# The first image's pipeline in a two-layer convolution kernel: another order of tensor adds, POOL adds, constants and weight sums

**Profile.** The page is one execution under the profiler, slowest core; times in us unless marked ns, Lnnn a source line. Parts: engine busy times, 40 slices in busy tenths (PEclk is TensorE's granted clock), DMA queues, the critical chain, the costliest instruction groups (busy, mean ns, idle before and its releaser), DMA issues.

```text
span 2031.6 us, 32663 instructions
## 1 busy us (share of the span) xinstructions
PE 1975.5 (97%) x10862; PEld 966.8 (48%) x10862; DVE 1814.3 (89%) x2101; ACT 1241.6 (61%) x2120; POOL 1672.5 (82%) x795
## 2 busy tenths in 40 slices
PE   7969999999999999999999999999999999999999
PEld 4434444444444444444444444444444444444455
DVE  6889999898999989999998999989899998999866
ACT  6857575665757667575665757566575765745431
POOL 3689888888888888888888888888888888888861
PEclk8979999999999999999999999999999999999999
DMA  4100202002020200202002020200202011000001
GB/s 182 64 1 19 91 28 90 20 28 93 28 91 28 91 30 28 92 28 91 29 33 82 28 89 29 91 28 28 93 28 91 28 65 55 28 28 28 28 37 55
DMA packets 36151, 107.89 MB, mean 53 GB/s; under 512 B 2961, under 2 KB 30705, under 8 KB 31985
## 3 DMA queue, kind: packets, MB, share of 16 engines
q1 hardware_dynamic: 35952, 105.55, 13.5%
HBM read 54.16 MB, written 51.38 MB: 52 GB/s over the span
## 4 chain that ended last, share of the span: by engine, by line
PE 80%; DVE 10%; issue 6%; ACT 3%; POOL 0%; DMA 0%; SPq 0%; DVEq 0%; ACTq 0%; POOLq 0%
PE PS L1025 60%; PE PS L991 5%; PE PS L1006 4%; PE PS L980 4%; PE PS L1164 3%; DVE PROD L744 3%; PE PS L1050 3%; ACT JUNK_X L467 2%; DVE WZ L779 1%; DVE PROD L746 1%; DVE HL L787 1%; DVE T L772 1%; DVE PROD L748 1%; ACT PS L536 1%; DVE X L794 1%
## 5 line engine op out<-in xcount | busy, mean ns | idle before, releaser
L1025 PE MATMUL PS<-HL,CW 128*128 128x456 f16 (+1 forms) x7560 | 1547.1, 354 | 1.0
L438 POOL TENSOR_TENSOR X<-X,PROD 128x912 f32<-128x912 f32 x630 | 1337.4, 2123 | 87.5 <-POOL X L438 44.4
L1025 PEld LDWEIGHTS PS<-HL,CW 128*128 128x128 f16 x7560 | 708.9, 97 | 721.1 <-issue 75.1
L525 ACT ACTIVATE WH<-PS,B,MASK 96x456 f16<-96x456 f32 x336 | 243.5, 725 | 313.6 <-PE PS L991 311.2
L467 ACT ACTIVATE JUNK_X<-X 128x784 f16<-128x784 f32 (+1 forms) x464 | 411.1, 889 | 17.4 <-POOL X L438 10.5
L744 DVE TENSOR_TENSOR PROD<-PS,XN 128x2736 f32<-128x2736 f32 x112 | 336.6, 3005 | 57.2 <-PE PS L1006 39.2
L438 POOL TENSOR_TENSOR X<-PROD 128x912 f32<-128x912 f32 x105 | 223.4, 2128 | 158.1 <-DVE PROD L744 158.1
L751 DVE TENSOR_TENSOR PROD<-PS,XN 128x1824 f32<-128x1824 f32 x112 | 230.1, 2054 | 62.7 <-PE PS L1006 49.2
L514 ACT ACTIVATE T<-PS,BNF 64x228 f16<-64x228 f32 x224 | 120.2, 536 | 248.9 <-PE PS L980 245.8
L779 DVE SCALAR_TENSOR_TENSOR WZ<-PS,B,WH 96x456 f16<-96x456 f32 x336 | 228.3, 679 | 22.2 <-ACT WH L525 21.9
L746 DVE TENSOR_TENSOR PROD<-PS,XN 128x1824 f32<-128x1824 f32 x112 | 229.4, 2048 | 1.9 <-POOL X L438 1.9
(11 more groups left out here) (81 smaller groups left out, 1001.5 us busy)
## 6 DMA issues: line engine op xcount, KB each, us to landing
out_dram<-X SPq DMA_DIRECT2D x111, 448.0 KB, 2.9
X<-x_dram SPq DMA_DIRECT2D x30, 1568.0 KB, 9.8
X<-x_dram SPq DMA_DIRECT2D x4, 784.0 KB, 6.5
X<-conv_w_dram SPq DMA_DIRECT2D x1, 2304.0 KB, 12.0
out_dram<-X SPq DMA_DIRECT2D x2, 224.0 KB, 1.9
X<-w2t_dram SPq DMA_DIRECT2D x1, 144.0 KB, 7.1
SEL<-sel_dram SPq DMA_DIRECT2D x1, 72.0 KB, 6.5
GAVG<-group_avg_dram SPq DMA_DIRECT2D x1, 64.0 KB, 8.1
```

What stands on the lines that cost most here:

```text
L438: pool.tensor_tensor(acc, PROD[:, 0, :, :] if i == 1 else acc, PROD[:, k, :, :], ALU.add).then_inc(added, 2 if i == 1 else 1)
L525: act.activation(WH[:, buf, :], PS[0:TPT * WROWS, WTILE, 0:WIDE], ACT.Identity, bias=B2[:, 2, i:i + 1], scale=MASK[:, :]).then_inc(high_re ...
L1025: ins = pe.matmul(PS[:, CONV + o, rows], CW[:, t, k, P * o:P * (o + 1)], HL[:, h, t, tap_of(b, k)][:, rows], start=first, stop=last)
```

**Timings so far.**

| what | value |
|---|---|
| time, median of 3 runs | 2034.71 us (2033.47 to 2035.45) |
| profiled execution: time, span | 2033.39 us, 2031.6 us |
| busy share PE, DVE, ACT, POOL | 97%, 89%, 61%, 82% |
| chain that ended last: PE L1025 | 60% |
| PE busy in 160 to 180 us and in 180 to 200 us | 20.00 us and 20.00 us, clock 0.99 and 1.00 |
| PE busy in 130 to 140, 140 to 150 and 150 to 160 us | 4.01, 3.93 and 4.63 us, clock 0.50 |
| VectorE instructions of one tile of the first image | 3.01 + 0.79 + 0.69 + 2.04 + 1.15 + 0.69 + 2.06 + 1.10 + 0.68 = 12.21 us |

**Reference program.**

```python
x = x + involution(_gn(x))      # layer 0
x = x + binary_conv(_gn(x))     # layer 1, x is (16, 256, 56, 56)
# involution: t = relu(bn(w1 . x)); weight = w2 . t + b2, 9 taps for each of 16 groups and each pixel
#   out = sum over 9 taps of weight[group, tap, pixel] * x[channel, shifted pixel]
# binary_conv: 3x3, 256 to 256 channels, weights = mean|w| over each output channel * sign(w)
# _gn: group norm, mean and variance over 8 channels and all pixels of one image
```

**Modification.** On TensorE in a tile of the first image the adds of products 0 and 1 come after the next tile's first weight tile, product 2 comes after the third selection, and product 4 goes into the next tile's step. There are fewer filler matmuls (`keep_clock`). GpSimd starts on a tile once all of its products are there, adds 5 to 7 to product 8, and adds the sum of TensorE last. The weights' absolute values are summed by 4 GpSimd adds and then by 12 matmuls in the second image's first step, instead of 7 adds and 2 matmuls at the end of the first image. Signs move to later steps of ScalarE. Five constants are issued by ScalarE; the convolution weights and the second image are asked for once the first image has landed. Ahead of the first step, the first selection comes before the second weight tile.

```diff
-            for dst, src in ((GAVG...), (W1...), (BN...), (W2F...), (B2...), (SEL...), (HSC...), (MASK...), (IDENT, identity)):
+            for dst, src in ((B2[:, 0, :], b2_rows), (HSC[:, :], half_scale), (SEL[:, :, :], tap_sel), (IDENT, identity)):
                 sp.dma_start(dst, src).then_inc(consts_loaded, 16)
+            for loaded in first_loaded:
+                sp.wait_ge(loaded, 16)
             sp.dma_start(WRAW, conv_w).then_inc(convw_loaded, 16)
             load_image(x_dram[1], 1)
...
             def sum_block_early(g, acc):
-                pool.wait_ge(last_ready, g + 1)
-                for i, k in enumerate(POOL_TAPS):
+                pool.wait_ge(prod_done, (g + 1) * TAPS)
+                for i, k in enumerate(POOL_TAPS[:-1]):
...
+                    pool.tensor_tensor(LAST, LAST, PROD[:, k, :, :], ALU.add).then_inc(added, 1)
+                pool.wait_ge(added, g * SUMS + len(POOL_TAPS) - 1)
+                pool.wait_ge(last_ready, g + 1)
+                pool.tensor_tensor(acc, acc, LAST, ALU.add).then_inc(added, SUMS - len(POOL_TAPS) + 1)
...
+            for dst, src in ((GAVG[:, :], group_avg), (BN[:, :], bn), (W1[:, :, :], w1t), (W2F[:, :], w2t), (MASK[:, :], low_mask)):
+                act.dma_start(dst, src).then_inc(consts_loaded, 16)
             act.wait_ge(ones_ready, 1)
...
                 high(j, 2, (im.parity + j) % 2)
+                if j > 0:
+                    early_sum(j - 1, im.parity, j - 1)
+                high(g, 0, buf)
                 normalise(*norm_block(im, j))
...
-                early_sum(j, im.parity, j)
...
+            dve.wait_ge(squares_ready, PIECES)
+            channel_stats(0, 0)
             dve.wait_ge(consts_loaded, 16 * CONSTS)
...
             def sum_weights():
...
+                pieces = [sign_part(i).start + k * KT * P for i in (0, SIGN_PARTS - 1) for k in range(PART_TAPS)]
                 for o in range(KT):
-                    ins = pe.matmul(PS[:, UP, o:o + 1], WRAW[:, P * o:P * (o + 1)], ONES[:, :], start=True, stop=True)
+                    for begin in pieces:
+                        ins = pe.matmul(PS[:, UP, o:o + 1], WRAW[:, begin + P * o:begin + P * (o + 1)], ONES[:, :], ...)
...
             weight_tile(0, 0, 0)
+            broadcast(0, 0, 0)
             weight_tile(0, 1, 0)
...
                 weight_tile(g, 2, buf)
-                keep_clock(4)
+                if g > 0:
+                    add_products(g - 1, 4)
+                else:
+                    keep_clock(4)
                 broadcast(g, buf, 1)
-                add_products(g, 0, 1)
+                keep_clock(2)
                 weight_tile(next_g, 0, next_buf)
-                add_products(g, 2)
...
-                keep_clock(3)
+                add_products(g, 0, 1)
                 broadcast(g, buf, 2)
+                add_products(g, 2)
                 weight_tile(next_g, 1, next_buf)
-                add_products(g, 3, 4)
-                if j == NB - 1:
-                    sum_weights()
+                add_products(g, 3)
```

More of the change, by code:

```diff
@@ L348, in _ @@
                 sp.dma_start(X[:, 0, t, part], x_dram[0, :, t, part]).then_inc(first_loaded[i], 16)
-            for dst, src in ((GAVG[:, :], group_avg), (W1[:, :, :], w1t), (BN[:, :], bn), (W2F[:, :], w2t),
-                             (B2[:, 0, :], b2_rows), (SEL[:, :, :], tap_sel), (HSC[:, :], half_scale), (MASK[:, :], low_mask),
-                             (IDENT, identity)):
+            for dst, src in ((B2[:, 0, :], b2_rows), (HSC[:, :], half_scale), (SEL[:, :, :], tap_sel), (IDENT, identity)):
                 sp.dma_start(dst, src).then_inc(consts_loaded, 16)
+            for loaded in first_loaded:
+                sp.wait_ge(loaded, 16)
             sp.dma_start(WRAW, conv_w).then_inc(convw_loaded, 16)
@@ L393, in sum_block_early @@
             def sum_block_early(g, acc):
-                pool.wait_ge(last_ready, g + 1)
-                for i, k in enumerate(POOL_TAPS):
+                pool.wait_ge(prod_done, (g + 1) * TAPS)
+                for i, k in enumerate(POOL_TAPS[:-1]):
                     if g + i > 0:
                         pool.wait_ge(added, g * SUMS + i)
-                    pool.wait_ge(prod_done, g * TAPS + PRODUCED[k])
-                    pool.tensor_tensor(acc, acc, PROD[:, k, :, :] if k < SUMS else LAST, ALU.add
-                                       ).then_inc(added, 1 if i + 1 < len(POOL_TAPS) else SUMS - i)
+                    pool.tensor_tensor(LAST, LAST, PROD[:, k, :, :], ALU.add).then_inc(added, 1)
+                pool.wait_ge(added, g * SUMS + len(POOL_TAPS) - 1)
+                pool.wait_ge(last_ready, g + 1)
+                pool.tensor_tensor(acc, acc, LAST, ALU.add).then_inc(added, SUMS - len(POOL_TAPS) + 1)
             def sum_abs(i):
-                adds = [(WRAW[:, sign_part(0)], WRAW[:, sign_part(i)])]
-                if i == SIGN_PARTS - 1:
-                    adds += [(WRAW[:, 0:KT * P], WRAW[:, k * KT * P:(k + 1) * KT * P]) for k in range(1, PART_TAPS)]
                 pool.wait_ge(abs_ready, i + 1)
[L409 to L412, removed]
+                if i > 1:
+                    pool.wait_ge(abs_added, i - 1)
+                pool.tensor_tensor(WRAW[:, sign_part(0)], WRAW[:, sign_part(0)], WRAW[:, sign_part(i)], ALU.add).then_inc(abs_added, 1)
             def step(im):
@@ L423, in step @@
                     if early(g):
-                        if 1 < j <= SIGN_PARTS and g < NB:
-                            sum_abs(j - 1)
                         sum_block_early(g, acc)
+                        for i in {4: (1, 2), 5: (3, 4)}.get(j, ()):
+                            sum_abs(i)
                         continue
@@ L587, in early_step @@
                 high(j, 2, (im.parity + j) % 2)
+                if j > 0:
+                    early_sum(j - 1, im.parity, j - 1)
+                high(g, 0, buf)
                 normalise(*norm_block(im, j))
[L589 to L595, removed]
+                for piece in ((0, 1), (2, 3), (4, 5), (6, 7), (), (), ())[j]:
+                    x_piece(im.n + 1, 1 - im.parity, piece)
+                for i in ((0,), (), (), (), (1, 2), (3, 4), (5,))[j]:
+                    signs(i)
                 if j == 4:
@@ L598, in early_step @@
                 high(g, 1, (buf + 1) % 2)
-                if j < SIGN_PARTS:
-                    signs(j)
-                early_sum(j, im.parity, j)
+                if j >= 2:
+                    x1_piece(im.n, im.parity, j - 2)
             def step(im):
@@ L614, in step @@
                         high(im.n * NB + j, 2, (im.parity + j) % 2)
+                    if j == 0 and second:
+                        early_sum(EARLY - 1, 1 - im.parity, NB - 1)
+                        x1_piece(0, 0, NB - 2)
                     if im.before and j >= 1:
@@ L815, in _ @@
                                          ).then_inc(squares_ready, 1)
+            dve.wait_ge(squares_ready, PIECES)
+            channel_stats(0, 0)
             dve.wait_ge(consts_loaded, 16 * CONSTS)
             setup(dve.tensor_scalar(BNF[:, 0:1], BN[:, 3:4], BN_EPS, None, ALU.add))
-            dve.wait_ge(squares_ready, PIECES)
-            channel_stats(0, 0)
             group_variance(0, 0)
@@ L860, in step @@
                         low_half(n - 1, 1, 1)
-                    if isinstance(n, int) and (n, j) == (1, 0):
+                    if isinstance(n, int) and (n, j) == (1, 1):
                         channel_scales()
@@ L1032, in sum_weights @@
                 pe.wait_ge(ones_ready, 1)
-                pe.wait_ge(abs_added, SIGN_PARTS - 1 + PART_TAPS - 1)
+                pe.wait_ge(abs_added, SIGN_PARTS - 2)
+                pe.wait_ge(abs_ready, SIGN_PARTS)
+                pieces = [sign_part(i).start + k * KT * P for i in (0, SIGN_PARTS - 1) for k in range(PART_TAPS)]
                 for o in range(KT):
-                    ins = pe.matmul(PS[:, UP, o:o + 1], WRAW[:, P * o:P * (o + 1)], ONES[:, :], start=True, stop=True)
+                    for begin in pieces:
+                        ins = pe.matmul(PS[:, UP, o:o + 1], WRAW[:, begin + P * o:begin + P * (o + 1)], ONES[:, :],
+                                        start=begin == pieces[0], stop=begin == pieces[-1])
                 ins.then_inc(abs_summed, 1)
@@ L1076, in early_step @@
                 next_g, next_buf = n * NB + b, (parity + b) % 2
-                broadcast(g, buf, 0)
+                if g > 0:
+                    broadcast(g, buf, 0)
                 if j == 5:
@@ L1119, in step @@
                         weight_tile(g, 2, buf)
+                    first = isinstance(n, int) and (n, j) == (1, 0)
+                    if first:
+                        add_products(EARLY - 1, 4)
                     if c:
@@ L1128, in step @@
                         weight_tile(next_g, 0, next_buf)
+                    if first:
+                        sum_weights()
                     if j == 4 and im.after:
```

**Estimate beforehand.** VectorE was taken to pace the first image, TensorE all from 160 us on. Terms -7.2 - 0.8 - 0.7 + 0.6 + 1.2 = -6.9 us gave 2027.8 us, with 2023.0 to 2031.8 us for 8 in 10.

**After the run.** New time over old: 0.9968, so close to no change.

The changed kernel takes 2026.76 us (median of 7, 2026.15 to 2028.54), the kernel before in the same comparison 2033.47 us: a ratio of 0.9968, 95% interval 0.9958 to 0.9977, so 6.7 us off. The profiled spans are 2031.6 and 2024.7 us, 6.9 us apart. The first fence is the timeline of the changed kernel: start, us, engine, line, what, and in brackets the idle time ahead of the row and what ended it.

What follows compares the result with a forecast made beforehand.

Steps and rivals of the forecast that it cites:

- That step of the prediction: From 160 us on TensorE is busy without a break at full clock, so time gained earlier moves the end one for one.
- in the first image VectorE sets the pace: First image: VectorE limits a tile; its first two first multiplications stand 14.09 us apart, its instructions add up to 12.21 us.
- the wait for the third selection: VectorE's largest gap, 1.12 us ahead of the last double product; selection queued on TensorE behind product 2 and 0.83 us of filler.
- a wait of about 0.4 us: First image's tiles: a wait of about 0.4 us for ScalarE's copy was to go.
- The six later tiles: First image after its first tile: six steps gain 1.2 us each, 7.2 us together.
- The distance of 14.09 us: First image: time between VectorE's two first multiplications, 125.29 - 111.20, from which the gain per step was counted.
- The new step of 12.8 us: First image: a tile was to take 12.8 us, VectorE still waiting some 0.4 us for the adds of products 0 and 1.
- The first tile: First image's first step, partly at half clock: a gain of 0.8 us.
- The constants: Setup: the 1.26 us wait for the last constant was to shrink by perhaps 0.7 us.
- The selection ahead of the second weight tile: Setup: it was to cost up to its 0.56 us, as the first products follow that tile's split; summed as 0.6 us.
- The weight sums: Second image's first step: 24 loads instead of 4, about 3.6 us ahead of the third selection, 1.2 us counted as lost.
- The feared way to a slower time: GpSimd's later start holds VectorE's last product and second image's first sums back 1.5 us a step, near 2041 us; slower 0.04.

**Why the prediction was right in its time, and where one of its steps missed.**

The main cause of the 6.7 us is that a tile of the first image takes 12.77 us where it took 13.75 (the fifth, with VectorE's work on the next image's statistics, 13.81 where it took 14.82). Seven tiles, from the first multiplication of the image to that of the next image, went from 97.92 to 90.78 us, and ahead of the convolution nothing else moved by more than 0.4 us. With the setup put back as it was, the kernel still took 2026.22 us, 0.9965 of the time before. From 160 us on TensorE is busy throughout (20.00 us of the first 20), so the end moves with the start of the convolution: 158.85 to 151.94 us. That step of the prediction held.

The step that failed is "in the first image VectorE sets the pace", with the wait for the third selection as its largest gap. It is one of two limits. The other is a loop over ScalarE and GpSimd, 13.85 us from one copy of TensorE's sum to the next before the change: copy, four GpSimd adds, statistics that wait for those adds, a high half, signs, next copy. With the filler matmuls ahead of the third selection taken out of the kernel before and nothing else, the wait fell from 1.1 to 0.44 us, and still the kernel took 2034.13 us against 2034.25: ScalarE waited for GpSimd, VectorE for ScalarE, and tiles went back to 13.86 us; another 1.0 us went in the sixth tile of the profiled execution, where the granted clock fell to 0.50. With the statistics taken one tile later and the fillers kept, it took 2033.57 us against 2033.48. With both done, the first tile took 13.31 us, the next three 13.09 us each, and the time fell to 2031.71 us. The change removes both limits at once, which the prediction did not see: it lets GpSimd start on VectorE's last product instead of on the copy, takes the statistics one tile later, and clears the way of the third selection. With three fillers put back into it, a tile took 13.44 us and the kernel 2031.68 us against 2034.25. Between the 13.09 us with both limits taken out and the 12.77 us of the change the largest difference in the traces is a third wait: the next tile's first weight tile now stands ahead of the adds of products 0 and 1, and VectorE's wait for ScalarE's high half of it, 0.38 us before and with both limits taken out, is gone; it was not changed by itself in a run. The prediction counted a wait of about 0.4 us, but put it down to ScalarE's copy.

The sizes, term by term:
- The six later tiles: 7.2 us forecast, 6.27 measured (83.93 to 77.66 us). The distance of 14.09 us was taken as that of a usual tile, but it belongs to the tile with the weight sums; a usual one was 13.75 us. The new step of 12.8 us, with a wait of 0.4 us left behind the adds of products 0 and 1, was right: 12.77 us and 0.53 us.
- The first tile: 0.8 us forecast, 0.87 measured (13.99 to 13.12 us).
- The constants: 0.7 us forecast, 0.12 us measured at the statistics (14.13 to 14.01 us), which is within what executions of one setup differ by. The wait went, but the constants now move beside the image, whose last eighth is squared 1.15 us later (11.78 to 12.93 us). By the Trainium skill ("DMA: Bandwidth & Descriptors", "Queues, rings and completion order") a DMA engine goes round between the queue rows that have work, a packet at a time. The trace, with a second queue of 688 packets and the later image, agrees with that; no run separates it from the other changes of the setup.
- The selection ahead of the second weight tile: 0.56 us forecast. The two first weight tiles were 2.58 us apart before (22.38 and 24.96 us) and are 3.08 us apart now (22.26 and 25.34 us), 0.50 us more.
- The weight sums: 1.2 us of loss forecast, 0.22 us measured for that step. They took 2.73 us, not 3.6, and VectorE waited 0.19 us behind them, as it had waited 0.21 us before. Their old place cost too: behind them VectorE waited 0.66 us for the next selection at the end of the first image, against 0.32 us in other tiles, and 1.26 us with the two limits taken out. The seventh tile, 14.09 to 12.78 us, has that gain.
- Not forecast: 0.37 us gained between the second tile of the second image and the first convolution.

The misses nearly cancel: 0.9 us too much for the tiles and 0.6 us for the constants, against 1.0 us too much loss at the weight sums and the 0.37 us. A sum that comes out is no proof of its terms.

With the fillers put back, the selection started at 63.72 us, after a filler group of 0.83 us, and VectorE waited 1.20 us in place of 0.53. By the Trainium skill ("TensorE: Matmul & The Clock Gate", "Step-by-step: what each phase is for") matmuls stay in program order and only weight loads are pulled ahead; this trace agrees. The feared way to a slower time, GpSimd's later start, did not come about in the first image: in its last tile GpSimd, with two weight sums in the step, still waited 0.23 us for VectorE. Only ahead of the second image's second tile does the profile name a GpSimd add for a wait of VectorE, 0.40 us, against the 1.5 us a step that were feared.

**What to carry to other kernels.**

Before a gap on the pacing engine is counted as gain, look for a second cycle of nearly the same length: take any instruction that comes once per tile, on each engine, and follow what releases it back to itself. Here two cycles stood at 13.75 and 13.85 us, and removing either alone bought nothing that the time shows. Read the period from several tiles, not from one that carries extra work, and count a filler matmul as a cost where a short matmul that another engine waits for stands behind it.

**What was not expected of the hardware.**

In the sixth tile, where TensorE has little to do for about 4 us, the granted clock fell in some profiled executions and not in others. With the changed kernel's setup put back as it was, the windows show it fall to 0.50, the lower level of 1.2 GHz:

```profile
94.00:96.00 2.00, 0.79 (x5) 0.11 (x3) 1.97 (x2) 1.91 (x3) 1.92 (x2) 1.00 0.55 232
96.00:98.00 2.00, 1.47 (x9) 0.92 (x9) 1.95 (x4) 0.00 (x0) 1.87 (x2) 0.85 0.00 0
98.00:100.00 2.00, 2.00 (x5) 1.11 (x4) 2.00 (x2) 1.53 (x2) 2.00 (x2) 0.50 0.00 0
```

In the changed kernel, whose tiles have the same code, TensorE was busy for 0.93 and 1.33 us in the first two of these windows, and the clock stayed at 1.00. The tile took 14.44 us with the fall and 12.76 us without, 1.7 us. Two of the changed kernel's seven times lie near 2028.5 us and five between 2026.1 and 2026.8; that the clock makes this difference is likely by its size, but was not tested. Three filler calls ahead of the third selection do not keep the clock up by themselves: with them put back into the changed kernel the clock fell there as well, to 0.50, and that tile took 15.12 us in place of 13.44, in one execution of 2034.4 us where the median is 2031.68. In the old order it fell in both kernels without these fillers (tiles of 14.77 us) and in neither of the two with them (13.75 and 13.74 us). One profile of each does not settle whether the fillers had a part in that.
